# The seventh product one chunk of down earlier, in a two-layer routed kernel

**Profiler page.** One profiled execution on the slowest core, in us unless ns is written; L12 is line 12 of the kernel. 1 busy time (PEld: TensorE's weight loads), 2 busy tenths in 40 slices (PEclk: granted clock), 3 DMA queues, 4 the chain that ended last, 5 costly groups with the idle time before them and its releaser, 6 DMA issues.

```text
span 2631.7 us, 49748 instructions
## 1 busy us (share of the span) xinstructions
PE 2581.5 (98%) x16172; PEld 2337.1 (89%) x16172; DVE 1829.7 (70%) x2597; ACT 1386.0 (53%) x2355; POOL 341.5 (13%) x388
## 2 busy tenths in 40 slices
PE   6999999999999999999999999999999999999998
PEld 4888888888888889989899899898998889999898
DVE  5777787777778766777666777667777664555565
ACT  3555555555555555555555555555555553433453
POOL 3344443433434000000000000000000000000000
PEclk9999999999999999999999999999999999999999
DMA  6666666666666444444444444444444443444454
GB/s 222 201 227 220 235 224 221 209 222 221 222 216 222 156 153 147 147 149 143 140 154 138 151 142 144 144 156 134 157 133 145 145 143 112 129 129 125 143 176 145
DMA packets 219661, 443.65 MB, mean 169 GB/s; under 512 B 60752, under 2 KB 60880, under 8 KB 219472
## 3 DMA queue, kind: packets, MB, share of 16 engines
q1 hardware_dynamic: 201024, 375.51, 43.9%
q0 software_dynamic: 18432, 67.12, 7.4%
q10 hardware_dynamic: 144, 0.28, 0.0%
HBM read 375.70 MB, written 67.11 MB: 168 GB/s over the span
## 4 chain that ended last, share of the span: by engine, by line
PE 90%; DVE 5%; issue 1%; ACT 1%; DMA 1%; SPq 0%; DVEq 0%; ACTq 0%
PE y_ps L459 9%; PE y_ps L461 9%; PE y_ps L460 9%; PE o_ps L459 6%; PE o_ps L460 6%; PE o_ps L461 6%; PE up_ps L460 6%; PE up_ps L461 6%; PE up_ps L459 6%; PE gate_ps L459 5%; PE gate_ps L461 5%; PE gate_ps L460 5%; PE pair_ps L460 4%; PE pair_ps L461 4%; PE pair_ps L459 4%
## 5 line engine op out<-in xcount | busy, mean ns | idle before, releaser
L894 DVE TENSOR_TENSOR w_lo<-w_raw,w_hi 128x1792 fp32r<-128x1792 f32 (+1 forms) x281 | 519.2, 1848 | 120.9 <-ACT w_hi L639 120.8
L741 ACT ACTIVATE silu<-up,w_bias 128x256 f32<-128x256 f32 x208 | 106.2, 510 | 667.4 <-DVE up L1032 667.4
L639 ACT ACTIVATE w_hi<-w_raw 128x1792 fp32r<-128x1792 f32 (+1 forms) x281 | 427.8, 1522 | 39.1 <-DMA w_bias<-we_dram 39.0
L459 PE MATMUL y_ps<-hid_hi,d_hi 128*128 128x512 f32 (+2 forms) x1120 | 427.3, 382 | 8.3 <-DVE hid_lo L894 8.3
L461 PE MATMUL y_ps<-hid_hi,d_lo 128*128 128x512 f32 (+2 forms) x1120 | 420.7, 376 | 0.0
L460 PE MATMUL y_ps<-hid_lo,d_hi 128*128 128x512 f32 (+2 forms) x1120 | 419.7, 375 | 0.0
L459 PE MATMUL up_ps<-x_hi,w_hi 128*128 128x256 f32 (+2 forms) x1328 | 383.8, 289 | 16.5 <-DVE x_lo L894 13.6
L461 PE MATMUL up_ps<-x_hi,w_lo 128*128 128x256 f32 (+2 forms) x1328 | 385.1, 290 | 0.0
L460 PE MATMUL up_ps<-x_lo,w_hi 128*128 128x256 f32 (+2 forms) x1328 | 384.9, 290 | 0.0
L459 PE MATMUL gate_ps<-x_hi,w_hi 128*128 128x256 f32 (+2 forms) x1120 | 330.9, 295 | 3.4 <-DVE gate L1050 3.1
L461 PE MATMUL gate_ps<-x_hi,w_lo 128*128 128x256 f32 (+2 forms) x1120 | 325.6, 291 | 0.0
(11 more groups left out here) (134 smaller groups left out, 5128.6 us busy)
## 6 DMA issues: line engine op xcount, KB each, us to landing
w_raw<-we_dram SPq DMA_DIRECT2D x433, 256.0 KB, 2.8
w_raw<-sums SPq DMA_DIRECT2D x208, 512.0 KB, 3.6
w_raw<-we_dram SPq DMA_DIRECT2D x208, 384.0 KB, 4.4
x_raw<-xt_dram SPq DMA_DIRECT2D x132, 256.5 KB
made<-we_dram POOLq DMA_DIRECT2D x64, 512.0 KB, 3.8
sums<-made POOLq DMA_DIRECT2D x64, 512.0 KB, 4.0
out<-late SPq DMA_DIRECT2D x128, 256.0 KB, 4.5
w_bias<-we_dram SPq DMA_DIRECT2D x283, 3.0 KB, 4.4
```

The source lines that it names most:

```text
L459: nc.tensor.matmul(ps, left_hi, right_hi, start=start, stop=False, skip_group_check=more)
L639: nc.scalar.activation(out, raw, ACT.Copy).then_inc(done, 1)
L741: nc.scalar.activation(silu[:, j % 2, HALF:N], up2[:, :], ACT.Silu, bias=bias[:, 0:1])
L894: nc.vector.tensor_tensor(out, raw, hi, ALU.subtract).then_inc(done, 1)
```

**Starting point.**

- median of 3 runs: 2627.92 us (2626.81 to 2632.94)
- the profiled execution: 2633.53 us, span 2631.7 us
- TensorE busy: 2581.5 us (98%)
- VectorE busy: 1829.7 us (70%)
- ScalarE busy: 1386.0 us (53%)
- granted TensorE clock: 0.999
- copies `half` (line 727): 208, that is 26 passes of `whole` with 8 rounds

**Computes.**

```python
expert = argmax(cond_8, axis=-1)
up   = x @ W_up[expert].T + b_up[expert]          # 512 -> 1024
gate = x @ W_gate[expert].T + b_gate[expert]
x1   = x + (silu(up) * gate) @ W_down[expert].T + b_down[expert]
h    = einsum('btc,erc->bter', x1, As)            # 8 x 16 ranks
out  = x1 + x1 @ W_base.T + b_base + 2.0 * einsum('bter,eor,be->bto', h, Bs, cond_8)
```

**Change tried.** Of down's four output chunks three stood ahead of the seventh product and one behind it. Now two stand ahead and two behind. Nothing else is changed: waits, buffers and the other engines' programs stay.

```diff
                     down_wait(d_t, at)
-                    for d in range(DC - 1):
+                    for d in range(DC // 2):
                         down_part(d_t, G, at, d)
                     pe.wait_ge(half_ok, r + 1)
                     x_there(X_T3)
                     blocks(chain, j, W_S3, X_T3, False).then_inc(chain7_ok, 1)
-                    down_part(d_t, G, at, DC - 1)
+                    for d in range(DC // 2, DC):
+                        down_part(d_t, G, at, d)
                     pe.wait_ge(five_ok, r + 1)
```

**Estimate beforehand.** TensorE, busy for 98% of the span, was taken as the bound. Losses of 0.5 to 0.6 us in round 1 and 0.1 each in rounds 2 and 5, some 0.75 us in 26 passes, give 19 us: 2647 us, range 2636 to 2656.

**After the run.** Run time stayed within half a per cent, up by 0.39%.

| | before | after |
|---|---|---|
| median | 2628.2 us (6 runs, 2626.8 to 2632.9) | 2639.3 us (6 runs, 2638.0 to 2643.8) |
| ratio | | 1.0039, 95% interval 1.0028 to 1.0049 |
| span of the profiled execution | 2631.7 us | 2642.0 us |
| granted TensorE clock | 0.999 | 0.999 |

By the medians the kernel is 11.1 us slower.

A forecast was written before the change was run, and what follows sets the result against it.

The forecast's parts named there:

- Direction and place: TensorE ahead of the seventh product in rounds 1, 2 and 5: waits for half make the kernel slower, chance 0.84.
- 19 us for the waits for the copy: Seventh product's waits for half in rounds 1, 2 and 5: some 0.75 us in each of 26 passes.
- round 0: Among rounds 0, 3, 4, 6, 7: outputs or the lora product stand before down, so half is long ready.
- Rounds 2 and 5: Seventh product: half ends on the edge of its slot in round 2; 0.1 us lost in each of both rounds.
- Round 1: Seventh product: ScalarE also splits y first, half is 0.40 us late; with reaction 0.5 to 0.6 us lost.
- TensorE doesn't wait for those: Earlier up2, silu and next splits bring TensorE no gain; waits that could shrink are 6.8 and 2.9 us in all.
- The rival: ScalarE and VectorE run ahead, half in time in rounds 1, 2, 5, 9.7 us of waits go: 2618 us; faster 0.04.

**Why the prediction was right, and where its sum was off.**

**The main cause.** The change lets TensorE reach the seventh product one chunk (0.70 us) earlier, while `half`, ScalarE's copy that this product waits for, comes no earlier: it stands behind the 1.69 us high-part split of the weights. In rounds 1, 2 and 5 of 8 only down covers that time, and the cover fell from three chunks to two. Between one trace of each kernel, counted from matmul start to matmul start, that wait adds 15.8 us; all else in these rounds comes to -3.5 us, which leaves 12.3 us, near the 11.1 us between the medians. Put back to three chunks in those three rounds alone, the kernel took 2627.8 us against 2630.2 before, ratio 0.9990; with two chunks in round 1 alone it took 2640.6 us, ratio 1.0041.

**Direction and place: right.** Forecast were 2647 us in a range of 2636 to 2656; measured 2639.3 against 2628.2. In place of 19 us for the waits for the copy, the traces have 15.8, and -3.5 for the rest. TensorE waits where it was said, and of the time lost only 4.5 us comes back, ahead of the fifth product. One stop was not foreseen: round 0 was to be covered by the outputs of an earlier tile, but the first pass has none there and lost 1.15 us, once.

**Rounds 2 and 5: right.** 0.1 us each was forecast from the 0.10 us by which a first matmul is longer where its operand comes just in time; 0.096 and 0.095 were measured (the copy is ready 0.05 us before its product is due, which is not soon enough).

**Round 1: the mechanism right, the term mis-sized.** The 0.5 to 0.6 us was read from one pass at 1230 us and multiplied by 26. It holds for 18 passes (0.54 to 0.62 us, 0.55 in the last sixteen), not for the other eight of the changed kernel, so the mean is 0.384 us and the term 10.0 us, not about 14. In those eight GpSimd still works, VectorE's split `hid_lo`, for which down waits, takes 1.25 to 1.27 us in place of 0.69, down starts 0.65 to 1.1 us late, and `half`, delayed less, is in time or nearly so. The trace of before held this: in its first ten passes TensorE loses 0.5 to 1.3 us ahead of down in round 1, in its last sixteen 0.18. The shield follows `hid_lo`, not the pass: in the two early passes where it took 0.69 us, the loss was 0.62 and 0.54 us there too. That GpSimd is what slows `hid_lo` is read from their overlap in time (the last section has the counts) and was not isolated by a run.

**"TensorE doesn't wait for those": the step that missed.** The prediction gave the earlier `up2` no gain, since the list of waits showed only 9.7 us in all, and it took TensorE's matmuls to follow one another without a gap. Counted from matmul start to matmul start less the usual spacing, TensorE lost 33.5 us in the 208 rounds of the kernel before. 12.2 us of that stood ahead of the fifth product (the second of a round in time), and 4.5 us of it went. In round 4 nearly every pass lost 0.16 us, too short to be listed as idle, because a matmul's shown length overlaps it. In the kernel before, the fifth product of round 4 started 0.17 us after its predecessor and its own second matmul followed 0.22 us later, where 0.12 us is usual for both; in the changed kernel both are 0.12 us. In round 3 the silu of `up2` stands ahead of ScalarE's high part of `a`, whose low part VectorE makes just before the second half of gate, and the fifth product of the next round waits for that half. It ended when the product was due, which cost 0.16 us; with `up2` one chunk earlier it ends 0.71 us ahead. So TensorE did wait, at one remove, for what the prediction named and set aside. The kernel with three chunks only in rounds 1, 2 and 5 kept this gain (6.4 us lost ahead of the fifth product against 12.2), and so did the kernel with ScalarE's split of y moved (5.4); the kernel with two chunks in round 1 alone, which leaves round 3 as it was, has 12.4.

**The rival: wrong.** It had ScalarE run ahead, the copy in time in rounds 1, 2 and 5, and the kernel at 2618 us. With the product order of the change kept and the split of y's third chunk moved behind the copy, round 1's loss fell from 0.384 to 0.020 us and the kernel took 2631.7 us, ratio 1.0008. So the copy is late by ScalarE's own order and does not come sooner by itself. With the copy ahead of the weights' split the wait for it was gone in all three rounds, but the kernel took 2674.6 us, since the late high part delays the low part, `up2` and the last product.

**What to carry to other kernels.**

A product moved ahead of other work gives up that work as cover for the wait in front of it. So look at when its last input is ready in each kind of round, and move it only where there is cover to spare. A margin read in one pass holds for that stretch; where another engine is active in one part of the run only, read one pass in each part, since an old wait just ahead can shield a new one. On a nearly full TensorE, count lost time from start to start: 105 stops of less than 0.25 us, most of them not listed as idle, add up to 14.1 us in the kernel before.

**What was not expected of the hardware.**

An input that is ready 0.05 us before its matmul is due still costs 0.10 us. The prediction had this from one row; how regular it is was not expected. In round 2 `half` ended at 1244.65 for a slot at 1244.70, the matmul started on time, and the second one followed after 0.22 us in place of 0.12. Over the 26 passes the mean loss in that round is 0.096 us. In the traces of all six kernels, the time from the end of `half` to the moment when the seventh product is due (0.2325 us after the start of the matmul ahead) goes with the loss like this:

| `half` ends | loss, us | rounds |
|---|---|---|
| 0.72 to 1.00 us late | 0.87 to 1.15 | 3 |
| 0.38 to 0.46 us late | 0.54 to 0.62 | 37 |
| 0.14 us late | 0.30 | 1 |
| 0.05 to 0.06 us early | 0.09 to 0.12 | 98 |
| 0.09 us early | 0.07 | 2 |
| 0.12 to 0.13 us early | 0.02 to 0.04 | 17 |
| 0.16 us early or more | at most 0.01 | 1090 |

So here a copy that ends 0.16 us ahead costs nothing, and each bit of time less than that is lost in full. The fifth product of round 4 fits: its input ended when it was due, and it lost 0.16 us in 25 of 26 passes.

VectorE's subtraction for `hid_lo` (two inputs in SBUF) took 0.69 us alone and up to 1.28 us beside GpSimd. In the traces of the kernel before and the changed one, 77 of the 84 that overlap a GpSimd addition took over 0.8 us, and none of the 348 others did. VectorE's additions that have one of their two inputs in PSUM (`up2` and the halves of gate) are not touched: the 165 that overlap a GpSimd addition took 0.41 to 0.43 us, as the others did. The Trainium skill ("GPSIMD Engine Reference", section "Specifications") says that GpSimd's SBUF interfaces are shared with VectorE, with contention for VectorE instructions that have two SBUF inputs. The trace agrees, in that `hid_lo` at 589.34 took 1.27 us beside a GpSimd addition at 589.32.
